# Spreading the input products of a two-lane GRU between its recurrent products

**Profiler page.** One profiled execution on the slowest core, in us unless ns is written; L12 is line 12 of the kernel. 1 busy time (PEld: TensorE's weight loads), 2 busy tenths in 40 slices (PEclk: granted clock), 3 DMA queues, 4 the chain that ended last, 5 costly groups with the idle time before them and its releaser, 6 DMA issues.

```text
span 799.4 us, 20453 instructions
## 1 busy us (share of the span) xinstructions
PE 744.4 (93%) x5794; PEld 669.7 (84%) x5794; DVE 712.9 (89%) x2534; ACT 501.2 (63%) x1835; POOL 552.2 (69%) x692
## 2 busy tenths in 40 slices
PE   1079999999999999999999999999999999999998
PEld 0069988999998999899988898889888888898887
DVE  6889988999998999899999999999999999999996
ACT  1036656766666666666666666666666666666664
POOL 6757776776776777677777767777777777777740
PEclk9989999999999999999999999999999999999999
DMA  2554998454788657658848353634447363443320
GB/s 86 75 27 39 29 39 39 37 36 31 36 34 33 37 38 36 35 34 33 39 34 35 33 35 38 37 30 37 36 34 32 36 37 36 29 36 36 34 24 21
DMA packets 31271, 29.21 MB, mean 37 GB/s; under 512 B 11290, under 2 KB 22556, under 8 KB 31260
## 3 DMA queue, kind: packets, MB, share of 16 engines
q0 software_dynamic: 17088, 17.86, 49.9%
q1 hardware_dynamic: 14172, 11.23, 4.9%
HBM read 27.67 MB, written 1.38 MB: 36 GB/s over the span
## 4 chain that ended last, share of the span: by engine, by line
PE 77%; DVE 10%; DMA 5%; ACT 3%; issue 3%; POOL 1%; DVEq 0%; SPq 0%; POOLq 0%
PE RC L481 32%; PE U L481 12%; PE RC L462 7%; PE RC L466 7%; PE RC L464 6%; DMA bias_rows<-ended_dram 4%; PE U L466 3%; PE U L462 3%; PE U L464 3%; PE xT L454 3%; DVE fresh L854 2%; DVE h L859 1%; DVE x_parts L768 1%; ACT cand L585 1%; DVE staying L841 1%
## 5 line engine op out<-in xcount | busy, mean ns | idle before, releaser
L391 POOL DMA_INDIRECT x_raw<-in_L_rec_embedding_dram,item_now x528 | 511.5, 969 | 204.0 <-issue 185.4
L577 ACT ACTIVATE r_gate<-RC 128x128 f32<-128x128 f32 x521 | 144.7, 278 | 176.6 <-PE RC L481 176.4
L481 PE MATMUL RC<-rh,w_h 128*128 128x128 f32 x1040 | 229.2, 302 | 10.2 <-DVE rh L820 10.2
L481 PE MATMUL RC<-h,w_h 128*128 128x128 f32 x1042 | 215.7, 289 | 1.4
L481 PE MATMUL U<-h,w_h 128*128 128x128 f32 x1040 | 201.3, 275 | 0.0
L462 PE MATMUL RC<-x_parts,w_x_hi 128*128 128x256 f32 x523 | 191.6, 366 | 3.9 <-DMA bias_rows<-ended_dram 3.9
L481 PEld LDWEIGHTS RC<-rh,w_h 128*128 128x128 f32 x1040 | 156.1, 189 | 34.5 <-DVE rh L820 14.8
L581 ACT ACTIVATE u_gate<-U 128x128 f32<-128x128 f32 x520 | 143.5, 276 | 49.4 <-PE U L481 46.2
L481 PEld LDWEIGHTS RC<-h,w_h 128*128 128x128 f32 x1042 | 161.4, 195 | 10.0 <-DVE h L859 5.1
L859 DVE TENSOR_TENSOR h<-kept,fresh 128x128 f32<-128x128 f32 x521 | 153.0, 294 | 17.2
L854 DVE SCALAR_TENSOR_TENSOR fresh<-u_gate,cand 128x128 f32<-128x128 f32 x521 | 152.5, 293 | 12.8 <-ACT cand L585 1.0
(11 more groups left out here) (121 smaller groups left out, 541.1 us busy)
## 6 DMA issues: line engine op xcount, KB each, us to landing
x_raw<-in_L_rec_embedding_dram,item_now POOLq DMA_INDIRECT x528, 3.7
turn_now<-turn_dram SPq DMA_DIRECT2D x65, 128.0 KB
bias_rows<-ended_dram SPq DMA_DIRECT2D x132, 1.0 KB
ranked<-sorted_dram SPq DMA_DIRECT2D x1, 516.0 KB, 3.8
records<-in_r_item_his_dram SPq DMA_DIRECT2D x1, 512.0 KB, 5.5
ended_dram<-ended SPq DMA_DIRECT2D x5, 64.0 KB, 5.5
len_row_i<-in_r_seq_lens_dram SPq DMA_DIRECT2D x1, 256.0 KB, 3.3
turn_dram<-turns SPq DMA_DIRECT2D x2, 128.0 KB, 4.6
```

Of the source, the lines that this page charges most:

```text
L391: pool.indirect_dma_start(x_raw[b][:, c, :], None, embedding[:, :], bass.IndirectOffsetOnAxis(item_now[b][:, c:c + 1], 0)).then_inc(s_x[b] ...
L481: return nc.tensor.matmul(out_cols, w_h[:, w], operand, start=False, stop=True, skip_group_check=True)
L577: nc.scalar.activation(r_gate[lane][:, :], RC[lane][j][:, r_col(step)], ACT.Sigmoid).then_inc(s_r[lane], 1)
```

**Timings so far.**

| what | value |
|---|---|
| median of three runs | 800.23 us (799.5 to 802.43) |
| the profiled execution's own time | 801.21 us |
| its span in the profile | 799.4 us |
| mean granted clock of TensorE | 0.996 |
| TensorE matmul busy | 744.4 us, 93% |
| TensorE weight load busy | 669.7 us, 84% |
| VectorE busy | 712.9 us, 89% |
| ScalarE busy | 501.2 us, 63% |
| GpSimd busy | 552.2 us, 69% |
| chain that ended last | TensorE 77%, VectorE 10%, DMA 5%, ScalarE 3% |

**Task.**

```python
def step(h, inp):
    xt, m = inp
    xh = jnp.concatenate([xt, h], axis=-1)
    g = jax.nn.sigmoid(xh @ gate_kernel + gate_bias)
    r, u = jnp.split(g, 2, axis=-1)
    xrh = jnp.concatenate([xt, r * h], axis=-1)
    c = jnp.tanh(xrh @ cand_kernel + cand_bias)
    h_new = u * h + (1.0 - u) * c
    h = jnp.where(m[:, None], h_new, h)
    return (h, None)

x = embedding[item_his]            # (512, 256, 64), D = 64, H = 128
user_eb = final h                  # (512, 128)
```

**Modification.** On TensorE the three input products of a group no longer stand together everywhere: they are called singly (`x_high`), in pairs (`x_low` and `x_bias`), or as three (`x_all`) behind a single one. For lane 0 the low product of the candidate now opens the bank, ahead of the reset products. The update bank is opened after ScalarE has read it (`s_u`), no longer after VectorE's product with u (`s_kept`). `s_lo` counts one for a half, no longer two. On ScalarE one update stands ahead of the second cast. On VectorE the turns lose their semaphore `s_staying` and its increments, and `put_away` and `keep_staying` of lane 0 change places.

```diff
-            def half(j, s, buffer, x_landed, ended_landed):
+            def half(j, k, s, buffer, x_landed, ended_landed):
                 i = 1 - j
-                x_candidate(j, 1)
+                x_high(candidate_cols(j, 1), 2, 1, j, False)
                 update(0, 0)
+                if k is not None:
+                    pe.wait_ge(s_u[1], s)
+                x_all(update_cols(1), 1, 1, j, True)
                 candidate(j, 0, 0, s)
-                pe.wait_ge(s_kept[1], s + 1)
-                x_update(j, 1).then_inc(s_xu, 1)
+                x_low(candidate_cols(j, 1), 2, 1, j)
+                x_bias(candidate_cols(j, 1), 2, 1, j).then_inc(s_xu, 1)
                 reset(j, 0, 1, s)
                 transposes(j, buffer, x_landed).then_inc(s_xT, 2)
                 update(0, 1)
-                pe.wait_ge(s_lo, s + 1)
+                pe.wait_ge(s_lo, 1 if k is None else k + 1)
+                x_low(candidate_cols(i, 0), 2, 0, i, start=True).then_inc(s_raw, 1)
                 pe.wait_ge(s_end[i], ended_landed)
-                x_reset(i, 1).then_inc(s_raw, 1)
+                x_bias(candidate_cols(i, 0), 2, 0, i)
                 reset(j, 1, 0, s + 1)
                 candidate(j, 0, 1, s)
-                x_reset(i, 0)
                 update(1, 0)
+                x_high(candidate_cols(i, 0), 2, 0, i, False)
+                x_all(reset_cols(i, 1), 0, 1, i, True)
                 candidate(j, 1, 0, s + 1)
-                x_candidate(i, 0)
+                pe.wait_ge(s_u[0], s + 2)
+                x_low(update_cols(0), 1, 0, i, start=True)
+                x_bias(update_cols(0), 1, 0, i)
                 reset(j, 1, 1, s + 1)
                 update(1, 1)
-                pe.wait_ge(s_kept[0], s + 2)
-                x_update(i, 0)
+                x_high(update_cols(0), 1, 0, i, False)
+                x_all(reset_cols(i, 0), 0, 0, i, False)
                 reset(i, 0, 0, s + 2)
                 candidate(j, 1, 1, s + 1)
...
@@ ScalarE, half
                 candidate(j, 0, 1, s)
+                update(1, 0, s + 1)
                 high_part(j, 1).then_inc(s_hi[1], 2)
-                update(1, 0, s + 1)
                 candidate(j, 1, 0, s + 1)
...
@@ VectorE, second step of a half with turns
-                        put_away(0, now + 1)
-                        keep_staying(0, now)
+                    keep_staying(0, s + 1)
+                    put_away(0)
...
-                                               ALU.is_equal, ALU.mult).then_inc(s_staying[lane], QUAD_STEPS)
+                                               ALU.is_equal, ALU.mult)
...
-                dve.wait_ge(s_staying[lane], s + 1)
-                dve.sem_inc(s_turn_seen, 1)
...
-                                dve.sem_inc(s_staying[lane], QUAD_STEPS)
...
-                        low_part(j, 1).then_inc(s_lo, 2)
+                low_part(j, 1).then_inc(s_lo, 1)
```

More of the change, by code:

```diff
@@ L211, in gru_kernel @@
         s_rh = [sem(f"rh_ready{l}") for l in range(LANES)]
-        s_staying = [sem(f"staying_ready{l}") for l in range(LANES)]
         s_kept = [sem(f"kept_ready{l}") for l in range(LANES)]
@@ L455, in transposes, with x_high, x_low, x_bias @@
                 return last
[L457 to L462, removed]
+            def x_high(out_cols, gate, lane, j, start):
+                nc.tensor.matmul(out_cols, w_x_hi[:, gate * H:(gate + 1) * H],
+                                 x_parts[j][:, lane, :, :].rearrange("p s b -> p (s b)"), start=start, stop=False,
                                  skip_group_check=True)
-                nc.tensor.matmul(out_cols, w_x_lo[:, w], operand, start=False, stop=False,
-                                 skip_group_check=True)
-                return nc.tensor.matmul(out_cols, bias_w[:, w], bias_rows[j][:, pair(lane)], start=False, stop=False,
+            def x_low(out_cols, gate, lane, j, start=False):
+                return nc.tensor.matmul(out_cols, w_x_lo[:, gate * H:(gate + 1) * H],
+                                        x_parts[j][:, lane, :, :].rearrange("p s b -> p (s b)"), start=start, stop=False,
                                         skip_group_check=True)
[L469 to L477, removed]
+            def x_bias(out_cols, gate, lane, j):
+                return nc.tensor.matmul(out_cols, bias_w[:, gate * H:(gate + 1) * H], bias_rows[j][:, pair(lane)],
+                                        start=False, stop=False, skip_group_check=True)
+            def reset_cols(j, lane):
+                return RC[lane][j][:, 0:HALF_STEPS * P]
+            def candidate_cols(j, lane):
+                return RC[lane][j][:, HALF_STEPS * P:]
+            def update_cols(lane):
+                return U[lane][:, 0:HALF_STEPS * P]
+            def x_all(out_cols, gate, lane, j, start):
+                x_high(out_cols, gate, lane, j, start)
+                x_low(out_cols, gate, lane, j)
+                return x_bias(out_cols, gate, lane, j)
             def recur(out_cols, gate, operand):
@@ L524, in _ @@
             pe.wait_ge(s_end[0], 16)
[L525 to L529, removed]
+            x_all(reset_cols(0, 1), 0, 1, 0, True)
+            x_all(reset_cols(0, 0), 0, 0, 0, True)
+            x_all(candidate_cols(0, 0), 2, 0, 0, False)
+            x_all(update_cols(0), 1, 0, 0, True).then_inc(s_raw, 2)
             reset(0, 0, 0, 0)
-            for k in range(2):
-                half(k, k * HALF_STEPS, k + 2, 64, 16 * ((k + 1) // 2) + 16)
+            half(0, None, 0, 2, 64, 16)
+            half(1, 1, HALF_STEPS, 3, 64, 32)
             with pe.Fori(0, m) as d:
                 for i in range(RING):
-                    half(i % 2, 8 * d + 2 * i + 4, i, 64 * d + 128, 32 * d + 16 * ((i + 3) // 2) + 16)
+                    half(i % 2, 4 * d + i + 2, 8 * d + 2 * i + 4, i, 64 * d + 128, 32 * d + 16 * ((i + 3) // 2) + 16)
             steps = 8 * m + 4
             pe.wait_ge(s_h[0], steps + 1)
-            pe.wait_ge(s_lo, steps + 2)
+            pe.wait_ge(s_lo, 4 * m + 3)
             for l in range(LANES):
@@ L813, in _ @@
                     dve.wait_ge(s_hi_first, 4)
-                    low_part(1, 1).then_inc(s_lo, 2)
+                    low_part(1, 1).then_inc(s_lo, 1)
             nc.vector.copy_predicated(items[:, :, 0:T], before_turn[:, :, :], ranked[:, first, 0:T]).then_inc(s_items, 1)
@@ L826, in keep, with put_away @@
                                         ALU.mult).then_inc(s_kept[lane], 1)
-            def put_away(lane, count):
-                dve.wait_ge(s_h[lane], count)
-                dve.sem_inc(s_turn_seen, 1)
+            def put_away(lane):
                 nc.vector.copy_predicated(first_final[lane][:, :], turn_now[:, lane, :], h[lane][:, :])
@@ L862, in half @@
             def half(j, s, turning, row_landed):
[L864 to L871, removed]
-                        put_away(0, now + 1)
-                        keep_staying(0, now)
[L874 to L897, removed]
-                                dve.sem_inc(s_staying[lane], QUAD_STEPS)
-                    if step == 1:
-                        dve.wait_ge(s_hi[1], now + 1)
-                        low_part(j, 1).then_inc(s_lo, 2)
@@ new lines, in half @@
+                turns_0 = j == 1 and 0 in turning
+                turns_1 = j == 1 and 1 in turning
+                reset(0, s)
+                blend(1, s + 1)
+                new_state(1, s + 1)
+                keep(0, s)
+                blend(0, s + 1)
+                new_state(0, s + 1)
+                reset(1, s)
+                if turns_0 or turns_1:
+                    dve.wait_ge(s_turn, row_landed)
+                    dve.sem_inc(s_turn_seen, 1)
+                if turns_0:
+                    stay(0, s + 2)
@@ new lines, in half @@
+                dve.wait_ge(s_hi[0], s + 1)
+                low_part(j, 0)
+                keep(1, s)
+                reset(0, s + 1)
+                blend(1, s + 2)
+                new_state(1, s + 2)
+                if turns_0:
+                    keep_staying(0, s + 1)
+                    put_away(0)
+                else:
+                    keep(0, s + 1)
+                if turns_1:
+                    stay(1, s + 2)
+                blend(0, s + 2)
+                if turns_1:
+                    put_away(1)
@@ L903, in double @@
+                new_state(0, s + 2)
+                reset(1, s + 1)
+                if turns_1:
+                    keep_staying(1, s + 1)
+                else:
+                    keep(1, s + 1)
+                dve.wait_ge(s_hi[1], s + 2)
+                low_part(j, 1).then_inc(s_lo, 1)
             def double(d, turning):
```

**Forecast.** The prediction took each lane's loop, 5.18 us a half, to lie above TensorE's 5.02 us, with gathers at 5.28. Allowing 5.33 us for 5.57 saved 0.24 us x 130 = 31 us, giving 769 us, range 745 to 796.

**Effect.** The kernel now needs 1.3% less time.

The new kernel takes 790.15 us (median of 4 runs, 789.82 to 790.54) against 799.92 us before; the ratio is 0.9872, with a 95% interval of 0.985 to 0.9893. The forecast was 769 us with a range of 745 to 796 us, which holds the time; the gain is 9.8 us where 31 were forecast. The profiled execution took 790.54 us, its span is 788.7 us.

The account below looks back on a forecast made before the run.

Parts of the forecast that it names:

- the 31 us forecast: Whole loop: 0.24 us less in each of 130 halves, 31 us in all, giving 769 us.
- 5.33 were allowed: One half of the loop: taken to need 5.33 us after the change in place of 5.57.
- the sum of TensorE's work: TensorE in one half: twelve recurrent products, eighteen input products and two transposes make 5.02 us.
- the length of a lane's loop: Each lane's recurrence: 1.08 + 1.51 = 2.59 us a step, 5.18 us for two, above TensorE's 5.02.
- the 1.08 us: Reset product to candidate product of a lane: the path over ScalarE and VectorE, read from 404.73 to 405.81.
- the forecast's count of the products between: TensorE between reset and candidate product: all four distances hold 1.12 to 1.14 us of other work after the change.
- the 0.22 us of the forecast's sum: TensorE: time of one recurrent product, from two recurrent and three input products taking 0.81 us.
- The forecast's strongest way to the other side: Shortened candidate-to-reset distances: four 0.15 us stalls with exposed loads, net 0.1 us a half slower, 813 us; slower chance 0.12.
- The few microseconds allowed for the waits and increments that VectorE lost: VectorE: its lost increments and waits, next to its state path, may give a few us of the gain.
- The gathers: GpSimd: 511.5 + 185.4 us in 132 rounds, 5.28 us a round, some of it waiting; they leave little more gain.

**Why the forecast had the right side and three times the gain.**

**Main cause of the outcome.** The median half of the loop went from 5.570 to 5.494 us, and 0.076 x 130 = 9.9 us stands beside a measured gain of 9.8 us. Of it 6.1 us come from the new orders on TensorE and ScalarE taken together, net of 4.3 us more of waiting for mask rows (read in the profiled executions of the old and the new kernel), and 3.7 us from the rest of the change. With both orders put back the kernel took 796.75 us, its quiet halves were back at 5.56 to 5.57 us, and the 3.7 us lay nearly all in the last halves with turns, 5.77 us where they had been 5.92. Whether these owe it to the semaphore that VectorE lost there or to another of the parts that stayed wasn't tested. Neither order is worth anything alone. With TensorE's old order under ScalarE's new one the kernel took 821.04 us, with ScalarE's old order under TensorE's new one 813.72 us, both slower than the 800 us of before. How far the gain fell short of the 31 us forecast is mostly a matter of the quiet half: 5.43 to 5.49 us where 5.33 were allowed.

**What was right.** The forecast took the half to be held by recurrent products whose operands came late, above the sum of TensorE's work, and it was not held by that work. With six of its 18 input products left out the new kernel still needed 5.44 us in a quiet half and took 783.68 us, some 6 us less, where six products of 0.12 us in 130 halves are 94 us. Moving input products in front of the candidate products did take their lateness away; their mean fell from 302 to 291 ns.

**The step that failed: the length of a lane's loop.** The forecast took 1.08 us from reset to candidate product and 1.51 us from there to the next reset, 2.59 us a step or 5.18 us a half, and then allowed 5.33 us. The new kernel's medians, start to start over its trace, are 0.489 (to the gate) + 0.319 (to r\*h) + 0.448 (to the candidate product) = 1.26 us for the first and 0.425 (to the tanh) + 0.310 (to fresh) + 0.326 (to h) + 0.385 (to the reset product) = 1.45 us for the second, 2.70 us a step, 5.40 us a half. The term that was mis-sized is the 1.08 us. It was read from a reset product whose h had been there for long, so that its weight load was hidden (404.73, 0.39 us long), with these two behind it in the kernel before and the candidate product at 405.81:

```profile
405.16 0.28 ACT L577 ACTIVATE r_gate<-RC 128x128 f32<-128x128 f32 x1 [0.21 <-PE RC L481]
...
405.47 0.29 DVE L820 TENSOR_TENSOR rh<-r_gate,h 128x128 f32<-128x128 f32 x1
```

That is 0.43 + 0.31 + 0.34 us, and it was the shortest of the four such distances of a half: their medians before were 1.08, 1.15, 1.26 and 1.25 us. In the new kernel all four are 1.19 to 1.26 us, where the forecast's count of the products between gave 1.12 to 1.14. The reset product now also arrives together with its operand and shows the load: in one quiet half it is 0.46 us long, with the gate 0.50 us behind it, 0.49 in the median. That is 0.06 us of the 0.18 us missed. Another 0.11 us lie between r\*h and the candidate product, 0.448 us where the row has 0.34. A product behind a reset product that shows its load starts 0.29 us after it (616.21 to 616.50) and not the 0.22 us of the forecast's sum, so what stands between reset and candidate in TensorE's order moves back too; that this makes the 0.11 us is argued from the timeline, not tested. The candidate products lost their lateness, as forecast: the tanh came 0.53 us after the product at 405.81 and comes 0.43 us after it in the new median. A part of it turned up at the resets.

The Trainium skill, "TensorE: Matmul & The Clock Gate", section "Step-by-step: what each phase is for", says that the queue of TensorE pulls weight loads ahead of running matmuls, so that the next weights load while this matmul runs. The trace agrees where the operand is early: the load at 614.66 stands 0.11 us ahead of its product at 614.77. Where the operand comes late, the load starts only behind it: h ends at 614.39, the load starts at 614.44, the product at 614.47.

**What the forecast didn't have: a second loop of the same length.** It counted VectorE only as a link in each lane, and not as a fixed order. The low part of the gathered rows waits there for a cast, the cast for the transposes, and u\*h, r\*h, fresh and h stand behind it. From reset product to reset product of lane 1 this makes 5.44 us for two steps. With (u - 1) times the candidate replaced by (u - 1) times u\*h, made before the candidate is there, a link leaves each lane's loop, and the quiet half stayed at 5.43 us (787.98 us in all, one run). Leaving out VectorE's low part, 0.89 us of its order, left it at 5.42 us (782.93 us, won at the turns). Only both together brought the quietest halves to 5.26 us and the median to 5.34 us (776.46 us). That two bounds stand at the same place is shown by this; that the second is exactly the loop through the cast is read from the timeline of one half, and which bound comes next at 5.26 us stays open.

**The partner on ScalarE.** The forecast passed over the swap of cast and update gate. It is the condition of the gain. The input products that open the update bank stand early now, and wait for the gate of the second step: with the cast ahead of it, the wait was 0.28 us 50 times between 300 and 600 us, nearly once in each of the 52 halves of 5.78 us. The forecast's strongest way to the other side was stalls of 0.15 us at each of the four resets of a half. It was seen in kind, 0.06 us more from reset product to gate in the median, but at less than half of its price.

**Turns and DMA.** The few microseconds allowed for the waits and increments that VectorE lost fit the 3.7 us of the change without the two orders, though these hold the earlier opening of the update bank as well. The forecast had no term for the mask rows: TensorE waited 8.2 us for them where it had waited 3.9; why stays open. The gathers, priced at 5.28 us a half at most, weren't a bound: the half with both removals took as little as 5.26 us.

**What to carry to other kernels.**

Where four engines run fixed orders around a recurrence, find the loop that closes and add it up start by start before pricing a move, from all products of a kind and not from the one row at hand; a slot that is lengthened for one product moves the lateness to the next, with its weight load. Look for a second loop of about the same length, through work that only shares an engine's order: a gain ends there. An order on one engine and the order on the engine behind it are one change, and trying one half of it can cost more than the whole brings. For judging distance to the bound, busy shares didn't help here: with six products of a half fewer the weight load's share fell from 87% to 75% and the quiet half didn't move.

**What the runs showed of the hardware.**

A single load of mask rows of 1 KB, issued at 237.83 us in the profiled execution, held a bias product until 241.07 us, and TensorE's granted clock fell after it. The timeline, and the busy time in two stretches (us, PE, PEld, DVE, ACT, POOL busy, granted clock, DMA share, GB/s):

```profile
237.83 0.62 SPq L290 DMA_DIRECT2D bias_rows<-ended_dram  x1
...
241.07 0.39 PE L467 MATMUL RC<-bias_rows,bias_w 128*128 128x256 bf16 x1 [2.66 <-DMA bias_rows<-ended_dram]
...
243.24 0.44 PE L467 MATMUL RC<-bias_rows,bias_w 128*128 128x256 bf16 x1
```

```profile
236.00:242.00 6.00, 3.34 (x25) 3.06 (x25) 2.91 (x10) 1.89 (x8) 4.34 (x7) 0.92 0.85 43
242.00:248.00 6.00, 6.00 (x41) 5.51 (x40) 4.08 (x15) 3.38 (x13) 2.02 (x3) 0.79 0.90 27
```

The half took 9.77 us where the median is 5.49 us. TensorE was idle for 2.66 us, and from 241.1 to 244.5 us the trace grants half the clock (1.2 of 2.4 GHz); the bias product shown in it took 0.44 us, those at full clock 0.28. In the kernel before, the same half took 6.51 us, with an idle time of 0.64 us and the full clock. Without the low products the clock fell in the same way after an idle time of 1.97 us, for 3.4 us as well.
